# Normalising and rounding the first eight tiles of a feed-forward in the stage ahead of it

## What was changed

The first two groups (eight tiles) get their second norm and fp4 rounding in the combining stage. In rounds 6 and 7 their x is loaded back from DRAM, in rounds 8 to 15 ScalarE and GpSimd normalise it, and in rounds 16 to 18 VectorE and ScalarE round it to fp4, a group of 1024 elements per partition at a time. The transposes into `xT_all` are issued in rounds 18 and 19. The rounded rows go to a DRAM scratch (`headq_dram`), since `xq_T` isn't there yet in this stage. The feed-forward begins by turning these eight tiles from DRAM into `xq_T`; its own norm runs on the other 56 tiles only, and K falls from 11 to 3. The loops of ScalarE, VectorE and GpSimd in it are the same lists, with a count for each stage.

```diff
+HEAD_GROUPS = 2
+HEAD = HEAD_GROUPS * G
...
-    half, both, K, U = FF // 2, 2 * FF // P, 11, 2
-    PAIRS = TILES // U
+def phase_norm_ffn(nc, ps, x_dram, headq_dram, mhalf, xT_all, xq_T, GU, DN, W1, apart, loads, jobs):
+
+
+
+
+    half, both, K, U = FF // 2, 2 * FF // P, 3, 2
+    NORMED = TILES - HEAD
+    PAIRS, BEHIND = NORMED // U, HEAD // U
...
+            def turn_head(n):
+                sp.dma_start_transpose(xq_T[:, n], head_tiles[n]).then_inc(s_head[n], 16)
...
-            unrolled(TILES, [(0, even(load)), (6, even(turn_x)), (9, even(turn_q)), (K + 6, turn_h)], 4)
+            turn_head(0)
+            turn_head(1)
+            stages = [(0, NORMED, even(load)), (6, NORMED, even(turn_x)), (9, NORMED, even(turn_q)), (K + 6, TILES, turn_h)]
+            for s in range(TILES + K + 6):
+                for skew, many, work in stages:
+                    k = s - skew
+                    if 0 <= k < many:
+                        work(Tile(k, k % LAG, k // LAG, k % 4))
+                if 2 + s < HEAD:
+                    turn_head(2 + s)
...
-                        if t.slot4 % 2 == 0:
-                            pe.wait_ge(s_qturn[t.slot4 // 2], landed(pair_of(t)))
+                        if isinstance(t.n, int) and t.n < HEAD:
+                            pe.wait_ge(s_head[t.n], 16)
+                        elif t.slot4 % 2 == 0:
+                            pe.wait_ge(s_qturn[t.slot4 // 2], landed(pair_of(Tile(t.n - HEAD, t.slot, t.pair, t.slot4))))
...
+            scheduled(act, [(6, NORMED, even(lambda p: nq.act_magic(act, p))), (K, TILES, sigmoid(0)), (K, TILES, up_copy),
+                            (K + 8, TILES, output), (K + 5, TILES, hidden_hi), (K, TILES, sigmoid(1)),
+                            (3, NORMED, even(normalise)), (4, NORMED, even(upper)), (0, NORMED, even(row_sums)),
+                            (1, NORMED, even(row_squares)), (7, NORMED, even(quantised_hi)), (K + 8, TILES, weights_hi),
+                            (K + 2, TILES, lambda t: fq.act_magic(act, t))], 4, 16, 10)
...
+                            (5, NORMED, even(maxima_norm)),
+                            (6, NORMED, even(lambda p: nq.dve_round(dve, p))),
...
+        h16 = weights.gu16[:].rearrange("p a n -> p (a n)")[:, 0:HEAD * 2 * D].rearrange(
+            "p (h k d) -> p h k d", h=HEAD_GROUPS, k=G)
+        hq16 = ob[:].rearrange("p u k d -> p (u k d)").bitcast(F16).rearrange("p (h k d) -> p h k d", h=HEAD_GROUPS, k=G)
+        hq = Quant(ph, "hq", G * D, 1.0, work=[ps[:, 2 * n:2 * n + 2, :].rearrange("p b k -> p (b k)")
+                                               for n in range(HEAD_GROUPS)])
...
+        HEAD_LOAD, HEAD_SUM, HEAD_MEAN, HEAD_SQUARE, HEAD_ROOT, HEAD_NORM, HEAD_SCALE, HEAD_LOW, HEAD_TURN = (
+            6, 8, 11, 11, 14, 14, 16, 16, 18)
...
+                h = head_at(i, HEAD_LOAD)
+                if h is not None:
+                    sp.wait_ge(s_store[h % ROWS], 16)
+                    sp.dma_start(hx[:, h], views[2][h]).then_inc(s_hx[h], 16)
+                h = head_at(i, HEAD_TURN)
+                if h is not None:
+                    sp.wait_ge(s_hlo, h + 1)
+                    sp.wait_ge(s_out, LAG + (h + 1) * G // U)
+                    sp.dma_start_transpose(xT_all[:, h * G:(h + 1) * G].rearrange("p k c m -> p (k c) m"),
+                                           head_flat(h16[:, h])).then_inc(s_hturned[h], 16)
+            for h in range(HEAD_GROUPS):
+                sp.wait_ge(hq.lo, LAG + h + 1)
+                sp.dma_start(token_groups(headq_dram)[h], hq16[:, h]).then_inc(s_hstored[h], 16)
             for u in range(ROWS):
                 sp.wait_ge(s_store[u], 16 * len(range(u, GROUPS, ROWS)))
+            for h in range(HEAD_GROUPS):
+                sp.wait_ge(s_hturned[h], 16)
+                sp.wait_ge(s_hstored[h], 16)
...
+            def head_low(h):
+                pool.wait_ge(s_hhi, h + 1)
+                pool.tensor_tensor(h16[:, h, :, D:2 * D], hx[:, h], h16[:, h, :, 0:D], ALU.subtract).then_inc(s_hlo, 1)
+
...
+            for h in range(HEAD_GROUPS):
+                hq.low(pool, Tile(h, h, 0), hq16[:, h, :, 0:D], hq16[:, h, :, D:2 * D])
...
+            def head_sums(h):
+                act.wait_ge(s_hx[h], 16)
+                if h:
+                    act.wait_ge(s_hsum, h)
+                for g in range(G):
+                    ins = act.activation(hjunk[:, g], hx[:, h, g], ACT.Copy, accum_out=hsum[:, h, g:g + 1])
+                ins.then_inc(s_hsum, 1)
+
+            def head_squares(h):
+                act.wait_ge(s_haway, h + 1)
+                act.wait_ge(s_hsum, HEAD_GROUPS)
+                if h:
+                    act.wait_ge(s_hsq, h)
+                for g in range(G):
+                    ins = act.activation(hjunk[:, g], hx[:, h, g], ACT.Square, bias=haway[:, h, g:g + 1],
+                                         accum_out=hsquare[:, h, g:g + 1])
+                ins.then_inc(s_hsq, 1)
+
+            def head_normalise(h):
+                act.wait_ge(s_hshift, h + 1)
+                for g in range(G):
+                    ins = act.activation(hx[:, h, g], hx[:, h, g], ACT.Identity, scale=hrstd[:, h, g:g + 1],
+                                         bias=hshift[:, h, g:g + 1])
+                ins.then_inc(s_hxn, 1)
+                act.wait_ge(s_hxn, h + 1)
+                act.wait_ge(weights.s_turn, weights.gu_groups)
+                act.activation(h16[:, h, :, 0:D], hx[:, h], ACT.Copy).then_inc(s_hhi, 1)
+
+            def head_quantised(h):
+                act.wait_ge(s_y1, GROUPS)
+                hq.act_hi(act, Tile(h, h, 0), hq16[:, h, :, 0:D])
...
+                if head_at(i, HEAD_SUM) is not None:
+                    head_sums(head_at(i, HEAD_SUM))
+                if head_at(i, HEAD_SQUARE) is not None:
+                    head_squares(head_at(i, HEAD_SQUARE))
+                if head_at(i, HEAD_NORM) is not None:
+                    head_normalise(head_at(i, HEAD_NORM))
+                if head_at(i, HEAD_SCALE) is not None:
+                    hq.act_magic(act, Tile(head_at(i, HEAD_SCALE), head_at(i, HEAD_SCALE), 0))
+                if head_at(i, HEAD_SCALE + 1) is not None:
+                    head_quantised(head_at(i, HEAD_SCALE + 1))
...
+            def head_scale(h):
+                t, rows = Tile(h, h, 0), head_flat(hx[:, h])
+                dve.wait_ge(s_hxn, h + 1)
+                hq.dve_amax(dve, t, rows)
+                hq.dve_step(dve, t)
+                hq.dve_reciprocal(dve, t)
+                hq.dve_scale(dve, t, rows)
+
+            def head_round(h):
+                t = Tile(h, h, 0)
+                hq.dve_round(dve, t)
+                hq.dve_grid(dve, t)
+                hq.dve_value(dve, t)
...
                 if i in scaled_at:
                     weights.dve_scale(dve, scaled_at[i])
+                if head_at(i, HEAD_SCALE) is not None:
+                    head_scale(head_at(i, HEAD_SCALE))
+                if head_at(i, HEAD_SCALE + 1) is not None:
+                    head_round(head_at(i, HEAD_SCALE + 1))
```

More of the change, by code:

```diff
@@ L543, in act_evacuate @@
         act.activation(dst, src, ACT.Copy).then_inc(self.s_evac, 1)
-def phase_norm_ffn(nc, ps, x_dram, mhalf, xT_all, xq_T, GU, DN, W1, apart, loads, jobs):
-    half, both, K, U = FF // 2, 2 * FF // P, 11, 2
-    PAIRS = TILES // U
+def phase_norm_ffn(nc, ps, x_dram, headq_dram, mhalf, xT_all, xq_T, GU, DN, W1, apart, loads, jobs):
+    half, both, K, U = FF // 2, 2 * FF // P, 3, 2
+    NORMED = TILES - HEAD
+    PAIRS, BEHIND = NORMED // U, HEAD // U
     with Phase(nc, "ffn") as ph:
@@ L578, in phase_norm_ffn @@
         stage = nq.val[:].rearrange("p u k -> p (u k)")
+        s_head = [ph.sem(f"head{n}") for n in range(HEAD)]
         s_xin, s_turn, s_qturn, s_hT = (ph.slot_sems(n) for n in ("xin", "turn", "qturn", "hT"))
@@ L586, in phase_norm_ffn @@
         x_pairs = x_dram.rearrange("(n k p) d -> n p k d", k=U, p=P)
+        head_tiles = token_tiles(headq_dram)
         @block.sync
@@ L592, in load @@
                     sp.wait_ge(s_xn, p.n - LAG + LAG + 1)
-                sp.dma_start(xin[:, p.slot], x_pairs[p.n]).then_inc(s_xin[p.slot], 16)
+                sp.dma_start(xin[:, p.slot], x_pairs[BEHIND + p.n]).then_inc(s_xin[p.slot], 16)
+            def turn_head(n):
+                sp.dma_start_transpose(xq_T[:, n], head_tiles[n]).then_inc(s_head[n], 16)
             def turn_x(p):
+                first = HEAD + U * p.n
                 sp.wait_ge(s_lo, done(p))
-                sp.dma_start_transpose(xT_all[:, U * p.n:U * p.n + U].rearrange("p k c m -> p (k c) m"),
+                sp.dma_start_transpose(xT_all[:, first:first + U].rearrange("p k c m -> p (k c) m"),
                                        flat(x16[:, p.slot])).then_inc(s_turn[p.slot], 16)
             def turn_q(p):
+                first = HEAD + U * p.n
                 sp.wait_ge(nq.lo, done(p))
```

(80 more changed lines are left out.)

## The computation

```python
x = L0_attn_x
xn = _layernorm(x, axis=-1)
s = _L0_attn_ref(xn, ...)
g = _silu(_L0_ffn_ref(xn, ...))     # 16 experts, the best two per token, and a shared one
x = x + s * g                       # the combining stage ends with this x
xn = _layernorm(x, axis=-1)         # the second norm
s = _L1_attn_ref(xn, ...)
g = _silu(_L1_ffn_ref(xn, ...))
x = x + s * g

def fp4_quant_dequant(x):
    """Blockwise FP4 (E2M1) quantize + dequantize along the last dim."""
    xb = x.reshape(shape[:-1] + (shape[-1] // BLOCK, BLOCK))        # BLOCK = 16
    scale = jnp.max(jnp.abs(xb), axis=-1, keepdims=True) / 6.0
    scale = jnp.maximum(scale, jnp.float32(1e-12))
    xn = xb / scale
    idx = jnp.searchsorted(_MID, jnp.abs(xn))
    q = _GRID[idx] * jnp.sign(xn) * scale
    return q.reshape(shape)

def fp4_linear(x, w):
    return jnp.einsum('bsk,nk->bsn', fp4_quant_dequant(x), fp4_quant_dequant(w))

# _L1_ffn_ref, 256 -> 704 -> 256
gate = fp4_linear(x, w_gate)
y = fp4_linear(x, w_up)
h = jax.nn.silu(gate) * y
return fp4_linear(h, w_down)
```

## Baseline

| | |
|---|---|
| time, median of 3 (lowest to highest) | 1742.04 us (1741.34 to 1747.57) |
| profiled execution | 1742.1 us, span 1740.3 us |
| combining stage | about 654 to 889 us of the span |
| feed-forward stage | 889.8 to about 1320 us |
| busy over the span: TensorE, VectorE, ScalarE, GpSimd | 78%, 80%, 70%, 67% |

### Profiler output for the unedited kernel

The page is one execution under the profiler, slowest core; times in us unless marked ns, Lnnn a source line. Parts: engine busy times, 40 slices in busy tenths (PEclk is TensorE's granted clock), DMA queues, the critical chain, the costliest instruction groups (busy, mean ns, idle before and its releaser), DMA issues. The chain is left out here.

```text
span 1740.3 us, 63801 instructions
## 1 busy us (share of the span) xinstructions
PE 1359.5 (78%) x21833; PEld 954.5 (55%) x21834; DVE 1389.2 (80%) x3774; ACT 1217.2 (70%) x3356; POOL 1166.7 (67%) x1293
## 2 busy tenths in 40 slices
PE   3539999979999971345517999999987899999857
PEld 2515555557777741233304666666664566666646
DVE  7878887868888855787858999999974688888748
ACT  7817888858778763556657888888744677777645
POOL 6838888734344447665326999999874677787747
PEclk9999999989999985566668999999999999999969
DMA  7727778779999995576534666656552122222238
GB/s 257 236 86 178 208 208 201 197 158 180 214 214 209 202 194 186 173 226 196 189 97 98 123 129 127 125 126 127 111 108 52 47 52 54 53 51 53 50 103 292
DMA packets 495357, 256.27 MB, mean 147 GB/s; under 512 B 359357, under 2 KB 484864, under 8 KB 494720
## 3 DMA queue, kind: packets, MB, share of 16 engines
q1 hardware_dynamic: 482658, 219.11, 52.4%
q0 software_dynamic: 12576, 35.67, 6.3%
HBM read 79.52 MB, written 73.44 MB: 88 GB/s over the span
## 5 line engine op out<-in xcount | busy, mean ns | idle before, releaser
L242 PE MATMUL ps<-all_late,l_xq_T 128*128 128x352 f16 x1536 | 252.7, 316 | 62.8 <-DMA l_xq_T<-l_apart 35.9
L242 PEld LDWEIGHTS ps<-all_late,l_xq_T 128*128 (+1 forms) x1536 | 146.9, 99 | 154.9 <-DVE ffn_h L740 46.2
L242 PE MATMUL ps<-l0moe_W,all_xT_all 128*128 128x16 f16 (+2 forms) x1152 | 190.5, 312 | 30.5 <-ACT all_xT_all L941 22.4
L1514 POOL TENSOR_TENSOR all_late<-experts_se,all_mhalf 128x4 f32<-128x4 f32 (+1 forms) x77 | 76.3, 992 | 171.3 <-DVE experts_se L1704 160.4
L242 PE MATMUL ps<-l_Wq,all_xT_all 128*128 128x256 f16 x384 | 83.0, 380 | 119.5 <-DVE both_y L1962 96.9
L2357 POOL TENSOR_TENSOR all_late<-ret_pm,all_late 128x512 f16<-128x512 f32 x128 | 145.6, 1160 | 19.2 <-ACT all_late L2263 19.2
L242 PEld LDWEIGHTS ps<-l0moe_W,all_xT_all 128*128 128x128 f16 x1152 | 83.6, 100 | 114.7 <-ACT all_xT_all L941 26.1
L648 PE MATMUL ps<-all_late,ffn_hT 128*128 128x256 f16 x1088 | 131.8, 276 | 9.4 <-ACT l_xq_T L712 6.0
L242 PEld LDWEIGHTS ps<-l_Wq,all_xT_all 128*128 128x128 f16 x384 | 48.4, 132 | 144.5 <-DVE both_y L1962 101.8
L648 PEld LDWEIGHTS ps<-all_late,ffn_hT 128*128 128x128 f16 x1088 | 106.8, 99 | 29.8 <-issue 8.1
L242 PE MATMUL ps<-moe_E,experts_gT 128*128 x864 | 116.2, 275 | 0.2 <-DMA experts_gT<-slots_dram 0.2
(11 more groups left out here) (303 smaller groups left out, 4568.1 us busy)
## 6 DMA issues: line engine op xcount, KB each, us to landing
rows_dram<-all_late SPq DMA_DIRECT2D x72, 256.0 KB
ret_v<-ret_vpad SPq DMA_DIRECT2D x256, 64.0 KB
front_xin<-x SPq DMA_DIRECT2D x16, 512.0 KB, 4.6
x_dram<-front_x SPq DMA_DIRECT2D x16, 512.0 KB, 5.4
all_late<-x_dram SPq DMA_DIRECT2D x64, 128.0 KB
z_dram<-all_late SPq DMA_DIRECT2D x64, 128.0 KB
both_zin<-z_dram SPq DMA_DIRECT2D x16, 512.0 KB
both_xin<-x SPq DMA_DIRECT2D x16, 512.0 KB
```

The source lines that it names most:

```text
L242: mm = pe.matmul(out, lhs[a], rhs[b], start=first and n == 0, stop=last and n == 2, skip_group_check=True)
L1514: pool.tensor_tensor(rows[:, n % 4, which, :, 0], se[:, u, which], power[:, which], ALU.pow).then_inc(s_time, 1)
```

## A guess before measuring

It took VectorE as busy for 326.37 of 338 us in the steady stretch and the tail's rounds as waiting on one another. Sum: 21 us away, 25 back, 4 slower: 1745 us, range 1735 to 1755.

## Measured

The edit cost 0.54% of the run time.

| | median, lowest to highest | runs |
|---|---|---|
| before | 1742.81 us, 1739.37 to 1749.75 | 9 |
| after | 1753.84 us, 1750.90 to 1757.14 | 9 |

The medians lie 11.0 us apart. The ratio of after to before, taken over the runs, is 1.0054, 95% interval 1.0040 to 1.0069: 9.4 us slower on 1742.81 (0.0054 x 1742.81), 7.0 to 12.0 by the interval. The forecast was 1745 us, range 1735 to 1755.

The account below looks back on a forecast made before the run.

Parts of the forecast that it names:

- The hole: Between combining's last tile and the feed-forward's first product: products begin about 4 us in, before 24.8, so about 21 us go.
- The steady stretch gives nothing: Feed-forward behind the first product: norms of the other 28 pairs share steps with products as before, so nothing more gained.
- The rounding is on VectorE's chain: Tail of combining: two groups add 14 us, nearly all on VectorE's chain; ScalarE's copies ahead of gates about 1 and near 3.
- The turns and stores behind the last store: End of combining, behind the last addition: turns and stores of two groups queue after the last store, another 5 us, estimated.
- The norm on ScalarE and GpSimd: Combining, rounds 8 to 15: ScalarE's sums and squares may cost 2 us.
- the half per cent that was called likeliest: Whole kernel: a time within 0.5% of before, chance 0.56; slower by over 0.5% had 0.27.
- The way that was named to the other side: Combining's tail: waits absorb half the added VectorE work, stores land beside the last; cost some 12 us, kernel 1733; faster 0.17.

## Looking back

### Why the forecast held, and which term was too small

The main cause: the norm and the fp4 rounding that filled the hole ahead of the feed-forward's products were put into the combining stage, the rounding and the last transfers on the serial path at its end, and they cost more there than the hole did. The feed-forward's new half alone, with the old combining stage, is 22.4 us faster than before (ratio 0.9872); with both halves the kernel is 9.4 us slower (1.0054), so the work in combining costs 31.8 us, 27 to 37 by the intervals. The largest part of it is the rounding: with it left out the kernel took 16.8 us less than the change. The kernels with one thing left out or moved, below, were timed beside before in later measurements, where before itself took 1748.5 and 1750.2 us, so their ratios are compared with the change's; each difference has about 3.5 us of uncertainty either way.

1. The hole. The forecast was that the products start about 4 us into the stage in place of 24.8, and that 21 us go. The trace has 2.8 us, and the run with this half alone took 22.4 us less. Right.
2. The steady stretch gives nothing. Right in outcome: 374.6 us from the first to the last product before, 374.4 after. The reason given was that four of the 32 pairs had been normed in the hole before. That was read too high: by the trace of before VectorE had rounded two pairs and only begun on a third when the first product started at 914.6 us. So between the products it began the rounding of 29 pairs before and of 28 after, and was busy for 357.7 us before and 352.3 after; this didn't shorten the stretch.
3. The rounding is on VectorE's chain, about 14 us for two groups, and 4 more because ScalarE's copies of the rounded values stand ahead of its gates (the scaled SiLU that a group needs ahead of its last two operations on VectorE). Right: VectorE's seven operations took 6.9 us without a gap where a first half and a second half stood side by side, which is 13.7 for two groups, and it waited 1.20 and 2.77 us for the gates. From the load of x in round 16 to the last addition the stage took 38.3 us, and 20.2 both before and with the rounding left out. With the copies moved behind the gates the 4.0 us of waits were gone from the trace, but only 1.9 us of the tail went with them, as GpSimd then held up VectorE at another place, and the time of that kernel (ratio 1.0042) can't be told from the change's.
4. The turns and stores behind the last store, 5 us as an estimate. Right in kind, a little small: 10.6 us in place of 4.7 between the last addition and the next stage, and 7.2 us when they were left out.
5. The norm on ScalarE and GpSimd, which "may cost 2". This is the term that was mis-sized most: leaving it out took 5.6 us off (ratio 1.0022 against 1.0054; 2 to 9 us, so that it is above 2 is only just clear). The forecast priced ScalarE's sums and squares in rounds 8 to 15 and gave GpSimd's part and ScalarE's scaling and split no price. The cost that the traces show lies in these: from round 14 to 16 the stage takes 22.3 to 22.8 us without this work and 24.6 to 25.8 with it. Two things meet there. GpSimd's operations for the lower halves, 2.1 and 2.3 us, stretch operations of VectorE beside them from 0.17 to 2.81 us and from 1.67 to 3.54; and ScalarE scales and splits the rows in the same rounds ahead of its gate. With GpSimd's two operations left out VectorE's were short again, but it waited 1.90 and 2.33 us for ScalarE, and this stretch got 1.1 us shorter; the ratio, 1.0045, is inside the interval of the change.

The terms found (16.8, 7.2 and 5.6) make 29.6 us of the 31.8; the rest is within the intervals. The forecast's sum was 21 won and 25 given back, measured are 22.4 and 31.8. So the time lies inside the range and on the forecast side, but 5 us above the sum (which makes 1746 us on the 1742 of before, where 1745 was said) and just beyond the half per cent that was called likeliest.

The two traces, 12.8 us apart in their spans, add up too: 22.0 us won at the hole, 18.1 lost in the tail, 5.9 behind the last addition, 3.4 from round 14 to 16 and 8.0 in the rounds up to 14. The last of these is open. The old combining code alone was 9.6 us later than before at round 14 in another trace, so the 8.0 can't be charged to the change; without it the parts give 5.4 us, with it 13.4, and 9.4 was measured.

The way that was named to the other side, waits in the tail that absorb half of VectorE's added work, didn't come: the tail grew by all of it and by the waits for the gates.

### What to carry to other kernels

Work moved out of a hole between two stages pays only where the engine that must do it has room in the new place. The last rounds of a pipeline, where each round waits for the one before, can be as serial as the hole itself; here the tail grew from 20.2 to 38.3 us. Price the move by what it adds to the chain there, with the transfers that must land ahead of the barrier and the order in each engine's own list. Then look at what runs beside it on the other engines: an operation of 2.1 us on GpSimd held up one of 0.17 us on VectorE by 2.6 us here, but taking such operations away won only 1.1 us of the stretch, as ScalarE was nearly as late.

### What the runs showed of the hardware

- VectorE and GpSimd held each other up. Three times VectorE's operations with both inputs in SBUF took longer beside a 1024-wide subtraction of GpSimd: 2.81 us in place of 0.17, 3.54 in place of 1.67 for four, and, with the gate moved ahead, 2.05 in place of 0.16. The first and the last ended 0.03 and 0.01 us behind GpSimd's. The first two stand in all four traces with GpSimd's two operations (2.81 to 2.82 and 3.54 to 3.57 us); with these operations gone they were 0.17 and 1.67. The Trainium skill, "SBUF — State Buffer", section "Who interferes with whom", says that "A DVE instruction with two SBUF inputs contends with a GpSimd instruction that reads SBUF"; the trace agrees, 2.81 us in place of 0.17. One thing isn't explained: the operation of 2.81 us is recorded as begun 0.65 us ahead of GpSimd's subtraction, when at 0.17 us it would have been over.
- It goes both ways: in the kernel with the gate moved ahead, GpSimd's second subtraction began at 919.01 us, 0.02 us behind a VectorE addition of 1.23 us from two SBUF tensors, and took 3.19 us in place of 2.12.
- The same combining code took 189.0 us to round 14 in one execution and 198.6 in another. In slow rounds VectorE's operations of 0.17 us start 0.7 or 1.4 us apart in place of 0.2, in before as in after. Why is open. A single pair of traces can't price anything of less than some 10 us in these rounds; the ratios of several runs have to.
